# Adding x by an accumulating DMA into a copy made during the first two graph layers

## The diff under test

While `gat_layer` runs, SyncE also copies x to `x2`, from memory to memory: blocks 0 to 3 of each batch in layer one, blocks 4 to 6 in layer two, one transfer a batch, each block a contiguous run of 128 KB. Both layers wait at their end for their copies. In `last_gat_layer` the loads of x, the identity matmuls and the waits for x are gone. The store moves from SyncE to GpSimd's queue and adds to `x2` instead of overwriting it; its semaphores are now those of `dot_layer`, which starts from their counts. VectorE waits before the first block of a batch for the store that last read its buffer.

```diff
@@ -110,6 +110,7 @@
...
         self.out_dma = [s.sem(f"out_dma{i}") for i in range(RING_OUT)]
+        self.out_count = [0] * RING_OUT
         self.crowded = s.sb("crowded", [P, 1], I32)
@@ -1048,7 +1049,10 @@
...
 
-def gat_layer(nc, k, graph, table_in, layer, table_out):
+COPIED = (0, G0), (G0, BATCH)
+
+
+def gat_layer(nc, k, graph, table_in, layer, table_out, x, x_copy):
 
@@ -1072,6 +1076,7 @@
...
         stored = [s.sem(f"stored{i}") for i in range(2)]
+        x_copied = s.sem("x_copied")
         block = ctx.enter_context(nc.Block())
@@ -1111,6 +1116,19 @@
...
 
+            lo, hi = COPIED[layer]
+
+            def copy_x(a, last=False):
+                if last:
+                    n0 = (NBATCH - 1) * BATCH * P
+                    lo_row, hi_row = n0 + lo * P, min(n0 + hi * P, N)
+                    sp.dma_start(x_copy[lo_row:hi_row, :], x[lo_row:hi_row, :]).then_inc(x_copied, 16)
+                    if hi == BATCH:
+                        sp.dma_start(x_copy[N:NP, :], x[0:NP - N, :]).then_inc(x_copied, 16)
+                else:
+                    v, w = (t[bass.ds(a.i * (BATCH * P), BATCH * P), :].rearrange("(b p) f -> b (p f)", p=P) for t in (x_copy, x))
+                    sp.dma_start(v[lo:hi, :], w[lo:hi, :]).then_inc(x_copied, 16)
+
             def first():
@@ -1124,8 +1142,10 @@
...
                 store(a)
+                copy_x(a, after == 0)
 
             over_batches(sp, first, batch)
+            sp.wait_ge(x_copied, 16 * (NBATCH + (hi == BATCH)))
             for q in range(2):
@@ -1387,7 +1407,7 @@
...
 
-def last_gat_layer(nc, k, graph, table_in, x, x_out):
+def last_gat_layer(nc, k, graph, table_in, x_out):
 
@@ -1406,8 +1426,7 @@
...
         loaded = [s.sem(f"loaded{i}") for i in range(RG)]
-        x_loaded = [s.sem(f"x_loaded{i}") for i in range(RG)]
-        stored = [s.sem(f"stored{i}") for i in range(RG)]
+        stored = k.out_dma
         block = ctx.enter_context(nc.Block())
@@ -1429,11 +1448,27 @@
...
 
-            with pool.Fori(0, turns) as turn:
+            def store(a):
+
+                pool.wait_ge(averaged, (a.i + 1) * BATCH + AHEAD)
+                pool.sem_inc(passed, 1)
+                pool.dma_start(x_out[bass.ds(a.i * (BATCH * P), BATCH * P), :].rearrange("(b p) f -> p b f", p=P),
+                               x_rows[:, a.s], accum_op=ALU.add).then_inc(stored[a.s], 16)
+
+            def first():
                 for h in range(RG):
-                    gather(Batch(turn, h))
+                    gather(Batch(0, h))
+
+            def batch(a, after):
+                if after >= RG:
+                    gather(a.plus(RG))
+                store(a)
+
+            over_batches(pool, first, batch)
             for h in range(RG):
                 k.pool_count[h] += turns * 16 * BATCH
+                pool.wait_ge(stored[h], turns * 16)
+                k.out_count[h] += turns * 16
 
@@ -1442,34 +1477,19 @@
...
 
-            def load_x(a, last=False):
-                sp.wait_ge(stored[a.s], a.round * 16)
-                load_nodes(sp, x, x_rows[:, a.s], a.i, x_loaded[a.s], last)
-
-            def store(a):
-                sp.wait_ge(averaged, (a.i + 1) * BATCH + AHEAD)
-                sp.dma_start(x_out[bass.ds(a.i * (BATCH * P), BATCH * P), :].rearrange("(b p) f -> p b f", p=P),
-                             x_rows[:, a.s]).then_inc(stored[a.s], 16)
-
             def first():
...
                     load_own(Batch(0, h))
-                for h in range(2):
-                    load_x(Batch(0, h))
 
             def batch(a, after):
-                if after >= 2:
-                    load_x(a.plus(2), after == 2)
-                store(a)
                 if after >= RG:
+                    sp.wait_ge(averaged, (a.i + 1) * BATCH + AHEAD)
                     load_own(a.plus(RG))
...
             over_batches(sp, first, batch)
-            for h in range(RG):
-                sp.wait_ge(stored[h], 16 * turns)
 
@@ -1511,6 +1531,8 @@
...
                 dve.wait_ge(own_weighed, n + 1)
+                if b == 0:
+                    dve.wait_ge(stored[a.s], a.round * 16)
                 dve.tensor_tensor(x_rows[:, a.s, b, :], sums(a, b)[:, 0:F], rows[:, a.s, b, 1, 0:F],
@@ -1596,10 +1618,6 @@
...
                                  start=True, stop=False, skip_group_check=True)
-                if b == 0:
-                    pe.wait_ge(x_loaded[a.s], (a.round + 1) * 32)
-                nc.tensor.matmul(sums(a, b)[:, 0:F], k.ident[:], x_rows[:, a.s, b, :],
-                                 start=False, stop=False, skip_group_check=True)
                 nc.tensor.matmul(sums(a, b)[:, 0:F], k.ones_b[0:3, :], k.b2_parts[:],
@@ -1978,7 +1996,7 @@
...
         q_loaded = [s.sem(f"q_loaded{i}") for i in range(2)]
-        stored = k.out_dma
+        stored, stored_before = k.out_dma, k.out_count
         block = ctx.enter_context(nc.Block())
@@ -2026,7 +2044,7 @@
...
                 k.pool_count[h] += turns * 16 * BATCH
-                pool.wait_ge(stored[h], turns * 32)
+                pool.wait_ge(stored[h], turns * 32 + stored_before[h])
 
@@ -2279,7 +2297,7 @@
...
                 if b == 0:
-                    act.wait_ge(stored[a.s], a.round * 32)
+                    act.wait_ge(stored[a.s], a.round * 32 + stored_before[a.s])
                 nc.scalar.copy(out_rows[:, a.s, b, :], p_next[:, 0:F]).then_inc(row_done, 1)
@@ -2660,9 +2678,9 @@
...
         with nc.If(crowded == FITS):
-            gat_layer(nc, k, by_dst, tables[0], 0, tables[1])
-            gat_layer(nc, k, by_dst, tables[1], 1, tables[0])
-            last_gat_layer(nc, k, by_dst, tables[0], x, x2)
+            gat_layer(nc, k, by_dst, tables[0], 0, tables[1], x, x2)
+            gat_layer(nc, k, by_dst, tables[1], 1, tables[0], x, x2)
+            last_gat_layer(nc, k, by_dst, tables[0], x2)
         if_fit, k.pool_count = k.pool_count, dealt
```

## The program it belongs to

```python
h = jnp.maximum(_layernorm(x, axis=-1), 0.0)
x = x + _L0_gnn_ref(h, src, dst, W, al, ar, b)       # three graph layers
h = jnp.maximum(_layernorm(x, axis=-1), 0.0)
x = x + _L1_gnn_ref(h, src, dst, Wq, bq, Wk, bk, Wv, bv, Wo, bo)

def _gat_layer(x, W, al, ar, b, src, dst, apply_act):
    h = (x @ W).reshape(N_NODES, HEADS, HEAD_DIM)
    e = leaky_relu(sum(h * al)[src] + sum(h * ar)[dst], 0.2)
    a = segment_softmax(e, dst)
    out = segment_sum(h[src] * a[:, :, None], dst) + b
    return leaky_relu(out, 0.01) if apply_act else out
```

## The kernel as it stood

| | |
|---|---|
| median of 3 runs | 5248.55 us (5244.57 to 5249.78) |
| profiled execution, its own time | 5240.44 us |
| its span | 5238.8 us |
| TensorE matmul busy | 4876.1 us (93%) |
| VectorE busy | 4676.3 us (89%) |
| ScalarE busy | 2112.3 us (40%) |
| GpSimd busy | 2105.4 us (40%) |
| DMA, mean rate | 197 GB/s |
| moved by the hardware queue q1 | 846.49 MB |
| moved by the software queue q0 (GpSimd's) | 184.23 MB |

### Its profile

The page is one execution under the profiler, slowest core; times in us unless marked ns, Lnnn a source line. Parts: engine busy times, 40 slices in busy tenths (PEclk is TensorE's granted clock), DMA queues, the critical chain, the costliest instruction groups (busy, mean ns, idle before and its releaser), DMA issues. The chain is left out here.

```text
span 5238.8 us, 107088 instructions
## 1 busy us (share of the span) xinstructions
PE 4876.1 (93%) x23802; PEld 3584.3 (68%) x23802; DVE 4676.3 (89%) x14090; ACT 2112.3 (40%) x7228; POOL 2105.4 (40%) x1778
## 2 busy tenths in 40 slices
PE   4999799999989999997899897999999988999998
PEld 3777577777767777775666664555555556888887
DVE  7998699999979999997888886888888878999998
ACT  2565355555545555551111112333333323444443
POOL 0001344444444444426555541122112116777774
PEclk9999899999989999998999998999999998999999
DMA  4666454545445545437777775767677758999997
GB/s 134 204 219 209 132 159 155 161 155 159 147 130 163 157 155 163 154 124 225 239 239 241 239 215 188 230 226 233 223 236 231 228 204 226 248 242 246 241 246 158
DMA packets 928150, 1032.31 MB, mean 197 GB/s; under 512 B 78344, under 2 KB 845184, under 8 KB 928008
## 3 DMA queue, kind: packets, MB, share of 16 engines
q1 hardware_dynamic: 787448, 846.49, 49.9%
q0 software_dynamic: 140560, 184.23, 15.5%
HBM read 691.90 MB, written 469.55 MB: 222 GB/s over the span
## 5 line engine op out<-in xcount | busy, mean ns | idle before, releaser
L1092 POOL DMA_INDIRECT kept_rows<-table,gat_place x784 | 813.7, 1038 | 932.8 <-DVE gat_mean L1174 631.0
L1929 PE MATMUL qkv_product<-w_qkv,qkv_hidden_t 128*128 128x256 f32 (+1 forms) x3136 | 1079.8, 487 | 19.3 <-DVE qkv_rows L1819 18.3
L1289 PE MATMUL gat_p_next<-kept_w_gat,gat_mean_t 128*128 128x280 f32 x3136 | 880.9, 403 | 0.0
L1929 PEld LDWEIGHTS qkv_product<-w_qkv,qkv_hidden_t 128*128 128x128 f32 x3136 | 566.4, 191 | 254.3 <-issue 190.9
L1289 PEld LDWEIGHTS gat_p_next<-kept_w_gat,gat_mean_t 128*128 128x128 f32 x3136 | 577.5, 190 | 151.4 <-DVE gat_mean_t L1181 41.1
L1768 POOL TENSOR_TENSOR kept_rows<-qkv_xin,b_o_row 128x1792 f32<-128x1792 f32 x56 | 224.3, 4006 | 937.1 <-DMA out<-kept_rows 873.6
L1428 POOL DMA_INDIRECT kept_rows<-table,gat_place x392 | 427.0, 1089 | 377.9 <-DVE gat_x_rows L1514 176.0
L1997 POOL DMA_INDIRECT kept_rows<-kv_table,dot_place x392 | 448.4, 1144 | 248.9 <-DVE dot_mean L2105 107.6
L1354 ACT COPY gat_out_rows<-gat_p_next 128x264 f32<-128x264 f32 x784 | 297.4, 379 | 602.4 <-PE gat_p_next L1289 602.4
L1271 PE MATMUL gat_p_sum<-kept_rows,gat_onehot 128*128 128x264 f32 x1568 | 504.3, 404 | 20.5 <-DVE kept_rows L1158 3.1
L1345 ACT ACTIVATE gat_mean_t<-gat_p_mean,kept_b_col 128x128 f32<-128x128 f32 x1568 | 496.0, 372 | 52.1 <-PE gat_p_mean L1280 45.8
(11 more groups left out here) (261 smaller groups left out, 9966.1 us busy)
## 6 DMA issues: line engine op xcount, KB each, us to landing
kept_rows<-table SPq DMA_DIRECT2D x168, 896.0 KB, 5.1
table<-gat_out_rows SPq DMA_DIRECT2D x112, 924.0 KB, 4.3
kv_table<-qkv_rows SPq DMA_DIRECT2D x56, 1792.0 KB, 9.5
table<-order_rows_out SPq DMA_DIRECT2D x56, 924.0 KB, 4.2
q_table<-qkv_rows SPq DMA_DIRECT2D x56, 924.0 KB, 4.3
kept_er<-q_table SPq DMA_DIRECT2D x56, 924.0 KB
x<-gat_x_rows SPq DMA_DIRECT2D x56, 896.0 KB, 5.0
dot_own_v<-kv_table SPq DMA_DIRECT2D x56, 896.0 KB, 9.3
```

What stands on the lines that cost most here:

```text
L1092: pool.indirect_dma_start(rows[:, a.s, b, 0, :], None, table_in, bass.IndirectOffsetOnAxis(place[:, a.s, b:b + 1], 0), bounds_check=N - 1, ...
L1289: last = nc.tensor.matmul(p_next[q][:, 0:WCOLS], mean_t[:, ring(a, b), c, :], k.w_gat[:, layer + 1, c, :], start=(c == 0), stop=(c == 1))
L1929: last = nc.tensor.matmul(product[m][out][:, 0:cols], hidden_t[:, r, c, :], w[:, c, :], start=(c == 0), stop=(c == 1))
```

## Measured

The edit cost 2.8% of the run time.

| | before | after |
|---|---|---|
| median | 5248.27 us (4 runs, 5244.57 to 5249.78) | 5389.86 us (4 runs, 5388.09 to 5399.48) |
| ratio to before | | 1.0275 (95% interval 1.0257 to 1.0292) |
| span of the profiled execution | 5238.8 us | 5387.8 us |
| mean granted clock of TensorE | 0.976 | 0.897 |

A forecast was written before the change was run, and what follows sets the result against it. In layer three VectorE was the floor once TensorE was lightened, with GpSimd becoming pace setter; TensorE bounds the first two layers. 5248.5 - 45 (layer three) + 5 (copies) gave about 5208 us, range 5165 to 5252.

The forecast's parts named there:

- TensorE would need 8.1 us of a batch with the matmuls gone: Third layer: removing the identity matmuls takes 4.3 us of TensorE time off a batch, leaving about 8.1 us.
- VectorE would become the floor, at about 12.7 us a batch: Third layer: VectorE's 12.2 us is the floor; its softmax-transpose wait mostly goes, saving 1.0 us a batch, 56 us over the layer.
- GpSimd would set the pace at 13.3 us a batch, 3.6 of them for the store: Third layer: GpSimd needs 7.7 us for gathers, 2 for issue gaps and 3.6 for stores a batch.
- The strongest path to a slowdown, 5287 us through GpSimd: Third layer: all issue gaps and a longer store put GpSimd at 14.4 us a batch, 34 us more; slower had chance 0.14.
- The layer would gain 0.8 us a batch, 45 us: Third layer: with GpSimd's lag slow to reach VectorE, the gain is about 45 us rather than 56.
- The DMA engines would hold: Third layer: x's load goes, accumulating stores cost more; DMA should hold, as the last stage lives with share 0.94.
- The copy of x would hide in the first two layers but for some 5 us: First two layers: bound by TensorE with DMA at 0.50, they hide the copy except some 5 us at their ends.

## Afterwards

### Why the prediction was wrong

The main cause of the slowdown is the granted clock of TensorE. The change took the identity matmuls of x out of the third layer, and without them TensorE ran that layer at half clock: 0.51 against 0.98 in the same 550 us, with one-hot matmuls (those that add up the gathered rows) of 697 ns instead of 427. Nothing else in the change is needed for it: the kernel before with only those matmuls left out took 5379.34 us against 5246.0, at a clock of 0.52. And the changed kernel with discarded matmuls of the same size put back, whose results are overwritten, took 5263.75 us, at 0.98.

The forecast was 5208 us, faster, with 5252 us as the upper end; 5389.86 us was measured. Point by point:

- **TensorE would need 8.1 us of a batch with the matmuls gone.** This is the step that failed. It took 4.3 us off 12.4 us and left the remaining matmuls at their old durations. They got longer: TensorE was busy 539.94 of 550 us with 1637 matmuls, where 2493 had taken 495.53 us. A batch went from 13.5 to 15.9 us, and TensorE was busy for about 15.6 us of it, an estimate from these figures. The prediction had the clock (0.98) in the rows that it rested on and never asked what held it there.
- **VectorE would become the floor, at about 12.7 us a batch.** It didn't: its busy share in the layer fell from 88% to 75% (410.86 of 550 us), and its wait behind the softmax transposes, expected to go, grew from 38.2 to 94.7 us. With discarded matmuls of half the size, VectorE reached 92 to 95% in stretches at full clock. A batch of 13.5 us with VectorE at 88% would take 12.6 to 13.0 us at such shares, by an estimate. So the direction was right for full clock only, with 0.5 to 0.9 us a batch to gain where 1.0 was forecast; it was not measured over a whole layer.
- **GpSimd would set the pace at 13.3 us a batch, 3.6 of them for the store.** Mis-sized: one accumulating store of 896 KB cost it 1.78 us, although the last stage pays 1.63 + 1.95 us for the same bytes as two stores. With the full-size discarded matmuls and the clock up, its gathers, stores and issue gaps came to 481.6 of 550 us, about 11.8 us a batch by an estimate, and it still waited 68.3 us for VectorE. The strongest path to a slowdown, 5287 us through GpSimd, was therefore not the one that was taken.
- **The layer would gain 0.8 us a batch, 45 us.** This did not follow from the prediction's own terms: from 13.7 us a batch to 13.3 is 0.4 us, 22 us over the layer, and the 0.8 us was set between that and VectorE's 1.0 without a working. The 550 us also held nearly 41 batches, not 40, which makes its costs a batch about 2% too high. Neither decides the outcome.
- **The DMA engines would hold.** Right. With the full-size discarded matmuls their share in the 550 us was 0.81, against 0.79 before; in the changed kernel, at half clock, it was 0.69.
- **The copy of x would hide in the first two layers but for some 5 us.** About right: 2.5 us more ahead of the third layer's first average, 4.4 us with the full-size discarded matmuls. Of that, 1.3 us also showed in the kernel that made no copy and only left the matmuls out. The DMA share in layer two rose from 0.50 to 0.59, and TensorE stayed busy 593.84 of 600 us.
- **Left out: the end of the third layer.** The last store has to land before the projection can begin, and the accumulating store took 8.8 us (median) to land, the plain one 5.0. The stretch from the last average to the projection's first matmul grew by 7.1 us, from 35.1 to 42.2; with the plain stores kept and only the matmuls left out it stayed at 35.2. From the issue of the last store to the projection's first load it is 16.9 us after (3287.78 to 3304.72) and 10.6 us before (3149.05 to 3159.69).

The Trainium skill, in "TensorE: Matmul & The Clock Gate", section "What's actually happening", says of the clock gate: "the default state is throttled, and activity releases the throttle." This trace agrees in that more matmul work brought 0.51 back to 0.98. The table of states in the same section of the Trainium skill lists the half-speed state as idle or cold, and there the trace differs: the profile shows TensorE busy 98% of the time while it is at half clock. The measurement decides. A high busy share in the profile is no proof that the full clock is held, because matmuls at half clock are longer and fill the time by themselves. The profile models the ends of matmuls, so the 98% is its figure; the granted clock of 0.51 and the 15.9 us a batch do not hang on it.

### What to carry to other kernels

Before taking work off TensorE in a stage where it shares the pace with another engine, ask whether that work holds the clock, and test it alone: remove the matmuls and nothing else, and read the granted clock of that stage. A matmul that looks redundant may pay for itself; here 170.1 us of identity matmuls in 550 us kept the others at 427 instead of 697 ns. And read the granted clock beside every busy share, as a stage at 98% busy can be a stage at half speed.

### What the runs showed of the hardware

- In the changed kernel TensorE stayed at or near 1.2 GHz for some 900 us (mean clock 0.51) with the profile showing it 98% busy. A burst of 24 extra matmuls at the layer's start raised it to full clock, and that was lost again within about 10 us.
- Between the two levels there was no steady middle: with half-size discarded matmuls put into the changed kernel the clock alternated, at 1.00 in stretches of 21 us, at 0.50 in one of 14 us, and at 0.80 on average over 650 us.
- In this stage the accumulating store spared the DMA engines nothing. Over 550 us of the changed kernel with full-size discarded matmuls, at a clock of 0.98, the load of x was gone and the share still rose from 0.79 to 0.81, while the rate fell from 240 to 174 GB/s. The queue that carries these stores and the gathers took the time:

```profile
q0 software_dynamic: 50200, 56.08, 57.8%
q1 hardware_dynamic: 39467, 39.46, 23.2%
```

The columns are packets, MB and the share of 16 engines' time, for that kernel and those 550 us. In the kernel before, the same two queues took 12.2% and 66.5% of these 550 us.
- One accumulating store of 896 KB took GpSimd 1776 ns in the third layer of the changed kernel; two of 640 and 256 KB took 1634 + 1961 ns in its last stage.
